# Edge stage of a graph layer: gathers that also wait for TensorE, four block numbers read at once, a third value buffer in the k/v pass

## The edit

In the edge stage each gather waits for one more semaphore, one that TensorE raises: `summed[1]`, `reduced` or `spread[0]`. VectorE reads four block numbers with one call at every second step instead of one before each addition. In the k/v pass the values have three buffers instead of two, and the second copy of the first 16 keys of each head is made by ScalarE instead of VectorE.

```diff
-        vv = s.sb("vv", [P, 2, C])
+        vv = s.sb("vv", [P, 3, C])
...
                 def values(i):
...
-                    wait(act, summed, i - 1)
+                    wait(act, summed, i - 2)
...
-                        A.copy(vv[:, u, :], ps_v[u][:, 0:C]).then_inc(vv_made, 1)
+                        A.copy(vv[:, i % 3, :], ps_v[u][:, 0:C]).then_inc(vv_made, 1)
...
                 def put_k(i):
                     act.wait_ge(k_made, i + 1)
                     wait(act, prod_made, i)
+                    A.copy(kp[:, u, :, KO + HD:KO + HD + 16], kp[:, u, :, KO:KO + 16])
                     A.copy(ps_k[:, u, :].rearrange("p (h d) -> p h d", h=H), kp[:, u, :, KO:KO + HD]).then_inc(k_put, 1)
...
                 def keys(i):
...
-                    for a, n in ((KO, HD), (KO + HD, 16)):
-                        last = V.tensor_tensor(kp[:, u, :, a:a + n], k[:, :, 0:n], fac[:, u, H:2 * H].unsqueeze(2).to_broadcast([P, H, n]), ALU.mult)
-                    last.then_inc(k_made, 1)
+                    V.tensor_tensor(kp[:, u, :, KO:KO + HD], k, fac[:, u, H:2 * H].unsqueeze(2).to_broadcast([P, H, HD]), ALU.mult).then_inc(k_made, 1)
...
                 def released(d, m):
...
                     elif part == 0:
+                        wait(pool, summed[1], tau - LAG)
                         pool.wait_ge(prod_made[1], tau + 1)
                     elif part == 1:
+                        pool.wait_ge(reduced, min(D, tau + 1))
                         wait(pool, weighed, tau - LAG + 1)
                     else:
+                        pool.wait_ge(spread[0], min(D, tau + 2))
                         wait(pool, added, 2 * (tau - LAG))
...
+                held = []
+
                 def add(d, sub):
                     w, k = win(d)
-                    i = KS + 2 * k + sub
-                    j = dve.value_load(turns_w[0:1, w % 4, i:i + 1], min_val=0, max_val=NJ - 1)
+                    i = KS + 2 * k
+                    if k % 2 == 0 and sub == 0:
+                        held[:] = nc.values_load_multi_w_load_instructions(turns_w[0:1, w % 4, i:i + 4], engines=[mybir.EngineType.DVE], min_val=0, max_val=NJ - 1,
+                                                                           skip_runtime_bounds_check_because="the plan's numbers are counted up to NJ - 1")[1]
+                    j = held[2 * (k % 2) + sub]
```

More of the change, by code:

```diff
@@ L842, in values @@
                     act.wait_ge(v_done, i + 1)
-                    wait(act, summed, i - 1)
+                    wait(act, summed, i - 2)
                     if i == NT - 1:
-                        A.activation(vv[:, u, :], ps_v[u][:, 0:C], ACT.Copy, scale=keep["in_range"][:, 0:1]).then_inc(vv_made, 1)
+                        A.activation(vv[:, i % 3, :], ps_v[u][:, 0:C], ACT.Copy, scale=keep["in_range"][:, 0:1]).then_inc(vv_made, 1)
                     else:
-                        A.copy(vv[:, u, :], ps_v[u][:, 0:C]).then_inc(vv_made, 1)
+                        A.copy(vv[:, i % 3, :], ps_v[u][:, 0:C]).then_inc(vv_made, 1)
                 def roots(i):
@@ L939, in sum_singles @@
                             h = HH * c + r
-                            PE.matmul(ps_r[r * HD:(r + 1) * HD, c * RL:(c + 1) * RL], vv[:, u, h * HD:(h + 1) * HD], kp[:, u, h, DUOS:DUOS + RL],
+                            PE.matmul(ps_r[r * HD:(r + 1) * HD, c * RL:(c + 1) * RL], vv[:, i % 3, h * HD:(h + 1) * HD], kp[:, u, h, DUOS:DUOS + RL],
                                       start=False, stop=True, skip_group_check=True)
@@ L948, in sum_duos @@
                             h = HH * c + r
-                            last = PE.matmul(ps_g[c][r * HD:(r + 1) * HD, 0:DUOS], vv[:, u, h * HD:(h + 1) * HD], kp[:, u, h, 0:DUOS],
+                            last = PE.matmul(ps_g[c][r * HD:(r + 1) * HD, 0:DUOS], vv[:, i % 3, h * HD:(h + 1) * HD], kp[:, u, h, 0:DUOS],
                                              start=False, stop=True, skip_group_check=True)
```

## What the kernel has to compute

```python
# edge attention: per edge, scores of 8 heads, softmax over the edges of a destination, weighted sum
alpha = einsum(h[src], a_src) + einsum(h[dst], a_dst)
enc = relu(edge_attr @ edge_W.T + edge_b).reshape(-1, H, D)
alpha = leaky_relu(alpha + sum(enc * h[dst], axis=-1), 0.2)
ex = exp(alpha - segment_max(alpha, dst)[dst])
attn = ex / maximum(segment_sum(ex, dst)[dst], 1e-10)
out = segment_sum(h[src] * attn[..., None], dst) + bias
# dense attention: sums over all nodes n of products of normalized keys and values
kv_mod = einsum('bhni,bhnj,bhne->bhije', kn, kn, vN)
kv = einsum('bhnd,bhne->bhde', kn, vN)
vsum = sum(vN, axis=-2)
```

## Baseline

| what | before |
|---|---|
| median of 3 runs | 3902.88 us |
| profiled execution: its own time, its span | 3897.02 us, 3895.2 us |
| busy over the span: TensorE, VectorE, ScalarE, GpSimd | 86%, 70%, 57%, 46% |
| 1400 to 1900 us (edge stage): VectorE, TensorE, ScalarE, GpSimd busy | 473.94, 402.79, 369.83, 355.01 us |
| DMA share in that stretch | 0.79, 228 GB/s |
| 190 to 560 us (k/v pass for the most part): TensorE, VectorE, GpSimd busy | 350.46, 306.12, 255.93 us |
| granted TensorE clock, mean | 0.97 |

### Profiler output for the unedited kernel

How to read it: one execution, slowest core, us unless ns; L and a number is a source line. 1 busy time by engine, 2 the same in 40 slices (tenths; PEclk the granted TensorE clock), 3 DMA queues, 4 the chain that set the end, 5 groups by cost and what they waited for, 6 DMA issues and landing times. The chain is left out here.

```text
span 3895.2 us, 74867 instructions
## 1 busy us (share of the span) xinstructions
PE 3338.2 (86%) x21975; PEld 1731.7 (44%) x21975; DVE 2708.4 (70%) x5300; ACT 2212.2 (57%) x5963; POOL 1798.6 (46%) x1859
## 2 busy tenths in 40 slices
PE   5499999977888888888888888887699999999999
PEld 4344423323333333333333333333366666666665
DVE  8399933339999999999999999999733333333333
ACT  4466555646777777777777777777333333333332
POOL 4177756657777777777777777775000000000000
PEclk9799999989999999999999999999779999999999
DMA  7667666667777777777777777776220000000000
GB/s 216 175 194 216 217 202 220 220 195 222 226 229 228 228 229 229 228 228 225 228 229 228 228 227 227 229 228 178 68 76 1 10 10 0 9 9 4 6 9 9
DMA packets 374973, 617.47 MB, mean 159 GB/s; under 512 B 83560, under 2 KB 244711, under 8 KB 374368
## 3 DMA queue, kind: packets, MB, share of 16 engines
q1 hardware_dynamic: 274098, 344.90, 27.8%
q0 software_dynamic: 93408, 257.23, 24.6%
q10 hardware_dynamic: 7104, 11.01, 0.9%
HBM read 514.64 MB, written 98.17 MB: 157 GB/s over the span
## 5 line engine op out<-in xcount | busy, mean ns | idle before, releaser
L1677 POOL DMA_INDIRECT s_rows<-scratch_src_rows,s_idx_w x1356 | 1317.3, 971 | 557.6 <-issue 328.8
L1735 PE MATMUL s_ps_a<-s_rows,s_hot_e 128*64 128x264 f32 x3616 | 512.4, 402 | 200.5 <-DVE ke_sums L1974 142.5
L2345 DVE SCALAR_TENSOR_TENSOR kx_y_all<-e_ps_o,kx_gate,kx_y_all 128x256 f32 (+1 forms) x392 | 173.5, 480 | 684.6 <-PE e_ps_o L2400 684.6
L1904 DVE SCALAR_TENSOR_TENSOR s_enc<-s_enc,s_a_dst,s_ps_d 128x512 f32<-128x512 f32 x904 | 630.8, 739 | 5.4 <-PE s_ps_d L1704 5.2
L1778 ACT ACTIVATE s_enc<-s_ps_f 128x1024 f32<-128x1024 f32 x452 | 460.5, 1019 | 270.9 <-PE s_ps_f L1689 217.5
L1981 DVE TENSOR_TENSOR s_rows<-s_rows,s_ps_x 128x1024 f32<-128x1024 f32 x452 | 545.9, 1208 | 2.1 <-ACT s_a_w L1833 2.1
L1847 ACT ACTIVATE s_hot_e<-k_iota_row,s_rel_w 128x64 f32<-128x64 f32 x1808 | 480.5, 338 | 2.3 <-PE s_ps_a L1735 2.3
L1974 DVE TENSOR_TENSOR ke_sums<-s_ps_a,ke_sums 128x264 f32 x904 | 386.1, 427 | 102.0 <-DVE ke_sums L1974 73.6
L2359 ACT ACTIVATE ke_sums<-e_ps,kx_b,kx_g 128x448 f32<-128x448 f32 x224 | 162.4, 725 | 512.8 <-PE e_ps L2379 512.8
L1735 PEld LDWEIGHTS s_ps_a<-s_rows,s_hot_e 128*64 128x64 f32 x3616 | 257.0, 138 | 422.5 <-issue 314.5
L1717 PE MATMUL s_ps_s<-s_enc,s_head_sum 128*32 128x256 f32 x3616 | 290.2, 390 | 102.7 <-DVE s_enc L1904 72.0
(11 more groups left out here) (279 smaller groups left out, 4515.5 us busy)
## 6 DMA issues: line engine op xcount, KB each, us to landing
s_table<-scratch_dst_parts SPq DMA_DIRECT2D x904, 96.0 KB
s_rows<-scratch_pre_rows SPq DMA_DIRECT2D x113, 528.0 KB, 4.5
s_relb<-scratch_rel_rows SPq DMA_DIRECT2D x226, 256.0 KB
scratch_pre_rows<-m_rows SPq DMA_DIRECT2D x57, 528.0 KB
scratch_pre_rows<-n_rows SPq DMA_DIRECT2D x56, 528.0 KB
s_rows<-scratch_src_rows,s_idx_w POOLq DMA_INDIRECT x1356
s_feat<-scratch_step_parts SPq DMA_DIRECT2D x226, 54.0 KB
s_pen_w<-scratch_pen_rows SPq DMA_DIRECT2D x228, 48.1 KB
```

Source lines behind the costliest of these rows:

```text
L1677: pool.indirect_dma_start(out=rows[:, d % R, m, :], out_offset=None, in_=scr["src_table"], in_offset=bass.IndirectOffsetOnAxis(ap=idx_w[:, ...
L1735: last = PE.matmul(ps_a[t * WN:(t + 1) * WN, sub, 0:SRC_W], hot_e[:, d % 3, 2 * sub + t, :], rows[:, d % R, 2 * sub + t, :], start=True, s ...
L1904: V.scalar_tensor_tensor(out=enc[:, d % 3, c, :], in0=enc[:, d % 3, c, :], scalar=a_dst[:, c:c + 1], in1=ps_d[:, c, :], op0=ALU.add, op1=A ...
```

## Measured

Run time went down by 0.66%.

The changed kernel takes 3884.66 us (median of 10 runs, 3878.25 to 3889.02); the kernel before, run beside it, 3910.21 us (3902.05 to 3917.09). The ratio is 0.9934, 95% interval 0.9923 to 0.9946: faster by 0.66%, some 26 us. The forecast was 3828 us with a range of 3795 to 3878. The side was right; the gain is a third of the 75 us that were counted, and the time lies outside the range. The kernel before was itself 7 us slower in these runs than the 3902.88 us from which the forecast counted; a gain of 26 us against 75 does not hang on that.

The account below looks back on a forecast made before the run. The prediction took VectorE to bound the edge stage, with GpSimd the next limit. Its sum was 3902.9 - 75 - 2 = about 3826 us; it predicted 3828 us, range 3795 to 3878.

Parts of the forecast that it names:

- The bound: Edge stage: VectorE bounds it; its only sizeable idle time is 102.0 us before the additions, 0.226 us a step.
- The step that failed: Edge stage, between a step's two additions: 0.21 us idle, the read about 0.17; hiding it saves about 80 us.
- address arithmetic that stays: Edge stage, gap between additions: it may shrink only partly because address arithmetic remains; then 3860 to 3880 us.
- The gathers' waits: Edge stage: added waits on TensorE name events near what gathers already await; nearly no delay, no added issue time.
- The rival that was named: Edge stage: each added wait costs GpSimd about 0.1 us issue, 136 us; about 3913 us; slower by over 0.3%: 0.06.
- The k/v pass: VectorE loses about 0.2 us a tile, 10 us over 49, but gathers run back to back; gain 0 to 5 us.
- The next limit: Edge stage: GpSimd's 1356 gathers make about 1724 us, against 1850 now and 1770 after; part of gain may be lost.

## Looking back

### Why the prediction was wrong

**The main cause.** The kernel became 0.66% faster (3910.21 to 3884.66 us) because VectorE's reads of block numbers no longer delay it in those few steps where its additions had to wait for them. With the reads changed alone the kernel took 3881.95 us (ratio 0.9921), which is the whole gain. It was not 75 us because the forecast took its gain from the 0.21 us gap between a step's two additions, VectorE's only sizeable idle time, and the read did not make that gap. What fills it is a wait instruction and a register operation that come only when the first addition has ended. With the address of both rows worked out before the first addition the gap fell to 0.10 us and the kernel took 3855.62 us; with the order of the two waits changed as well it fell to 0.03 us and the kernel took 3813.46 us, ratio 0.9766.

**The bound: right.** The prediction said that VectorE bounds the edge stage and that its idle time there, 102 us before the additions, is what can be won. Taking that idle time from 102.0 down to 18.2 us gave 91 us in the end. VectorE was the limit in all of these kernels: between 1000 and 2600 us it was busy for 1515 us before, 1532 us in the changed kernel and 1586 us in the fastest (3813.46 us).

**The step that failed: what the gap consists of.** The prediction took the idle 0.21 us between two additions, took off the 0.04 us that an addition left idle after the rescale, and called the rest, 0.17 us, the read. That comparison differed in more than the read. After the rescale the row's address was already in a register, for the rescale works on the same row, and the wait for the rescale is the one named first, which rides on the addition itself. The pair of additions has neither: after the wait come 0.07 us for a wait instruction and 0.11 us for the address. The read lay ahead of the wait and was done before the 1.21 us weighing ended, since the queue runs ahead of the engine. It came out only in some of the eight steps of a window: the step with the rescale became 0.18 us shorter (its gap went from 0.39 to 0.21 us), the one in which VectorE takes two maxima around the second addition 0.22 us, two more 0.10 us together. That is 0.50 us a window of eight steps, 57 windows, about 28 us, where the prediction had about 80 us (75 in its sum); 5 us of them went back into the comparison below. The prediction did name "address arithmetic that stays" as a way to 3860 to 3880 us, but did not look for it in the queue and gave it no place in the sum.

The Trainium skill's page Perfetto Trace Analysis, section Per-engine timelines, describes this: an instruction of the sequencer alone waits in the sequencer and holds it, while VectorE's work is pushed into a wait queue and the sequencer goes on to the next. The traces agree: with the wait on an instruction of its own, what followed came 0.07 us later; with the wait on the addition, 0.03 us was left in all.

**The gathers' waits: right that they cost no issue time, wrong that they do nothing.** Alone they made the kernel 0.2% slower (3917.43 us, ratio 1.002). They move gathers against VectorE's one-hot comparison (it makes the matrix by which TensorE spreads rows), and in one step of eight the comparison took 0.66 instead of 0.48 us, 10 us in all. In the changed kernel the comparison takes 5.5 us more than before (114.6 against 109.1 us), in another step of the eight. The waits are not the only thing that does this: with the reads changed alone it took 113.2 us. The rival that was named, 0.1 us of issue for each wait, did not occur: with the waits alone, idle time put down to issue went from 328.8 to 322.1 us, and the median idle time before a gather stayed at 0.305 us.

**The k/v pass: right.** VectorE's small multiplication went, the products wait for ScalarE's copy instead, and a tile takes 5.66 us in both kernels. Alone this part measured a ratio of 0.9988 (0.9977 to 0.9998); no row of the trace accounts for so small a gain.

**The next limit: not reached.** GpSimd's 24 gathers of a window (eight steps), at 0.97 us and 0.30 us of issue, need 24 x 1.27 = 30.5 us. A window takes 31.17 us in the fastest kernel and 32.36 us in the changed one.

**The parts account for the whole.** The ratios of the reads, the gathers' waits and the k/v pass, each changed alone, multiply to 0.9921 x 1.002 x 0.9988 = 0.9929, against 0.9934 (0.9923 to 0.9946) for the change as a whole.

### What to carry to other kernels

Before an idle gap is charged to an instruction, look at the engine's own queue in it and sort its entries by whether they stand before or behind the wait: what stands before is often hidden, what stands behind shows in full. Then move address arithmetic ahead of the wait, and let the wait that passes last be the one that rides on the operation. Look as well at the mean of every other operation after any change that shifts one engine against another; when the addresses were worked out first, 38 us less of idle time came with 12.5 us more in a comparison that nobody had touched.

### What the runs showed of the hardware

A read of one number from a tile into a register of VectorE's, with its bound check, took 0.52 us of the queue's time (0.303 + 0.190 + 0.023) and 0.59 us from start to end; the read of four at once, without the check, took 0.343 us.

Of two waits put ahead of an addition, the one named first waited with the operation behind it and the other became an instruction of the queue: with the order changed, the wait instruction in front of the additions was the one for TensorE instead of the one for the addition before, and the idle time in the pair went from 0.10 to 0.03 us.

VectorE's one-hot comparison (bf16, 128 x 1024, one operand a per-partition scalar) and a gather issued by GpSimd slow each other only at certain offsets. Over the traces of the kernel before, the changed kernel, its three parts each changed alone and the one with the addresses first, taken together, by the time from the comparison's start to the end of the gather beside it:

| gather ends after the start by, us | 0 to 0.20 | 0.25 to 0.30 | 0.30 to 0.35 | 0.35 to 0.40 | 0.40 to 0.45 | 0.55 to 0.80 |
|---|---|---|---|---|---|---|
| comparisons | 81 | 11 | 112 | 59 | 99 | 322 |
| mean duration, ns | 480 | 538 | 576 | 633 | 683 | 480 |

Between 0.25 and 0.45 us the duration is the offset plus about 0.26 us, as if such a comparison could not begin before the gather's last 0.2 us; the three comparisons between 0.45 and 0.50 us took 0.72 us, and those that began still earlier in a gather were not held. The gather is held too, at another offset: the 78 gathers that began 0.10 to 0.20 us after a comparison's start took 1.15 us in the mean, the 101 that began 0.20 to 0.30 us after it 1.07 us, and those that began 0.30 to 0.50 us after it 0.95 us. The Trainium skill's page SBUF — State Buffer, section SBUF: two separate sides, says that VectorE in its fast modes and GpSimd share one pair of ports under an exclusive lock, held for the whole instruction. A lock fits the rows; a lock over the whole gather does not, since comparisons that lay wholly inside a 0.95 us gather took 0.48 us. That the lock is the cause was read from these offsets; no run isolated it.
